# High parts first, remainders last: the order of the split float32 passes in a DLRM attention kernel

## The chip, the cores and the metric

The kernel runs on one core of one Trainium2 chip. The metric is the device time of one execution in microseconds. Before the change, three runs gave a median of 1209.66 us (1209.4 to 1213.44).

## What is computed

Each of 1024 samples has 33 embeddings of 128 numbers, gathered from 33 tables by `ids`. All 528 pairs of different fields are multiplied elementwise, and an attention over the pairs weighs them:

```
e = stack of 33 gathered rows                      # 1024 x 33 x 128
row, col = triu_indices(33, k=1)                   # 528 pairs
inner = e[:, row] * e[:, col]                      # 1024 x 528 x 128
fm = relu(einsum('bpd,ad->bpa', inner, attn_W) + attn_b)
scores = einsum('ba,bpa->bp', gnn_feature, fm)
attn = softmax(scores, axis=1)
attn_output = einsum('bp,bpd->bd', attn, inner) * 100.0
h = concat([gnn_feature, attn_output, gnn_feature], axis=1)
y = relu(relu(h @ W_top1 + b_top1) @ W_top2 + b_top2) @ W_top3
```

All is float32. The large product is that with `attn_W`, 128 x 128 for each of 1024 x 528 pairs.

## The kernel before

**Tiling.** Four samples make a set, so there are 256 sets. A set has 4 x 528 = 2112 columns of pairs, with the 128 embedding numbers on the partitions. VectorE makes them in one product (`product`, L409) into one of three buffers of `x`. TensorE multiplies them by `attn_W` in two halves, A and B, of three chunks of 352 columns each; a chunk fills one PSUM bank. Each half has a slot of three banks, and two slots take turns. ACT turns each half into `fm` with a relu (L557), and TensorE makes the scores from `fm` (`score`, L739), 16 matmuls a set.

**The split.** A float32 matmul is slow, so only the first of the six chunks is multiplied plainly (L697). The other five (1760 columns) are split in two float32r parts. The high part is minus the pair values, rounded: ACT makes its first 1408 columns (`make_high`, L565), VectorE its last 352 (`end_high`, L416). The remainder `low` is the pair values plus that. VectorE makes its first 1056 or 1232 columns (`remainder`, L423). For the others a DMA from SP's queue copies the pair values into `low` (`copy_end`, L258), and a DMA from POOL's queue adds the high part to them in flight (`end_remainder`, L335); POOL waits for the copy, for VectorE's and for ACT's high part before it issues that. Each chunk then gets three passes into its bank: high part with minus the rounded weights (L687), high part with minus the weights' remainder (L688), remainder with the rounded weights (L689).

**Semaphores.** `high_made`: ACT's high part. `end_high_made`: VectorE's. `low_made`: VectorE's remainder. `end_made`: landing of the accumulating DMA, one semaphore for each of three buffers of the split. `main_done`: one half has been multiplied; relus, and the reuse of `x`, `high` and `low`, wait for it.

**Order.** Every engine has its order written out by hand. TensorE, for each pair of sets e and e + 1: half A of e; every fourth set a side job (transposes of the next gathered block L769, weighted sums of an earlier one L755); scores of the two sets before; half B of e; halves A and B of e + 1. ACT: relu B of e - 1; high part of e + 1; relu A of e; side copies; high part of e + 2; relu B of e; relu A of e + 1. VectorE: product and last high chunk of e + 2; remainder of e + 1; sums; product of e + 3; remainder of e + 2; last high chunk of e + 3. POOL: for each set the accumulating DMA, then the gather of a set nine further on. Every 32 sets there is a softmax, with work on VectorE and ACT between these. After the last set come the last weighted sums and the dense layers.

**The waits around the change.** In half A TensorE waits for a free slot and for the products, multiplies the plain chunk, and waits for `low_made`. Chunks 1 and 2 follow with three passes each. In half B it waits for a free slot, gives chunk 3 its three passes (its parts are from ACT and VectorE), waits for `end_made`, and gives chunks 4 and 5 theirs.

Of the kernel before, what the change touches and what calls it, by code (L numbers as in the profile page):

```python
# [10 lines left out]
def dlrm_tower_kernel(nc, gnn_t, ids_cols, table_base, table, w_top1, b_top1, w_top2, b_top2, w_top3, attn_w_t,  # L11
# [29 lines left out]
    CHUNK = HALF // 3  # L41
    PLAIN = CHUNK
    SPLIT = 2 * HALF - PLAIN
    BY_ACT = SPLIT - CHUNK
    X_RING, SPLIT_RING, FM_RING = 3, 3, 3
# [14 lines left out]
    with ExitStack() as ctx:  # L60
        def sb(name, shape, dt=fp32):
            return ctx.enter_context(nc.sbuf_tensor(name, shape, dt))

        def sem(name):
            return ctx.enter_context(nc.semaphore(name))
# [8 lines left out]
        high = sb("high", [P, SPLIT_RING, SPLIT], fp32r)  # L74
        low = sb("low", [P, SPLIT_RING, SPLIT], fp32r)
# [30 lines left out]
        main_psum = ctx.enter_context(nc.psum_tensor("main_psum", [P, 6, 512], fp32))  # L106
# [27 lines left out]
        high_made = sem("high_made")  # L134
        low_made = sem("low_made")
        end_high_made = sem("end_high_made")
# [46 lines left out]
        def slot(kind, n):  # L183
            return 3 * (turn_of[kind, n] % 2)
# [31 lines left out]
        def formed(s):  # L216

            return s + 2

        def split(s):  # L220

            return s - WHOLE + 1
# [5 lines left out]
        def split_uses(s):  # L228

            return len(range(WHOLE + (s - WHOLE) % SPLIT_RING, s + 1, SPLIT_RING))  # L230
# [437 lines left out]
        def _(pe):  # L668
            def free_slot(n):

                if n < 2:
                    return
                kind, i = turns[n - 2]
                if kind != "S":
                    pe.wait_ge(relu_done, 2 * i + (1 if kind == "A" else 2))
                    return
                if side_block(i) is not None:
                    pe.wait_ge(fields_copied, SIDE_COPIES * side_block(i))
                if side_last(i) is not None:
                    pe.wait_ge(last_copied, side_last(i) + 1)  # L680
                if side_final(i) is not None:
                    pe.wait_ge(final_multiplied, side_final(i) + 1)

            def passes(s, c, to):
                cols = slice(CHUNK * c - PLAIN, CHUNK * (c + 1) - PLAIN)
                h, l = high[:, s % SPLIT_RING, cols], low[:, s % SPLIT_RING, cols]
                nc.tensor.matmul(to, minus_w_high[:, :], h, start=True, stop=False)  # L687
                nc.tensor.matmul(to, minus_w_low[:, :], h, start=False, stop=False)  # L688
                return nc.tensor.matmul(to, attn_w_high[:, :], l, start=False, stop=True)  # L689

            def main_a(s):
                free_slot(turn_of["A", s])
                pe.wait_ge(product_ready, formed(s) if s > 0 else 1)
                at = slot("A", s)
                whole = 3 if s < WHOLE else 1
                for c in range(whole):
                    last = nc.tensor.matmul(main_psum[:, at + c, 0:CHUNK], attn_w[:, :],  # L697
                                            x[:, s % X_RING, CHUNK * c:CHUNK * (c + 1)], start=True, stop=True)
                if s >= WHOLE:
                    pe.wait_ge(low_made, split(s))  # L700
                    for c in range(1, 3):
                        last = passes(s, c, main_psum[:, at + c, 0:CHUNK])
                last.then_inc(main_done, 1)

            def main_b(s):
                if s > 0:
                    free_slot(turn_of["B", s])
                else:

                    pe.wait_ge(first_copied, 1 + SIDE_COPIES * (BSETS - 2))  # L710
                at = slot("B", s)
                if s < WHOLE:
                    pe.wait_ge(product_ready, formed(s))
                    for c in range(3):
                        last = nc.tensor.matmul(main_psum[:, at + c, 0:CHUNK], attn_w[:, :],
                                                x[:, s % X_RING, HALF + CHUNK * c:HALF + CHUNK * (c + 1)],
                                                start=True, stop=True)
                    last.then_inc(main_done, 1)
                    return
                for c in range(3):  # L720
                    if c == 1:
                        pe.wait_ge(end_made[s % SPLIT_RING], 16 * split_uses(s))
                    last = passes(s, 3 + c, main_psum[:, at + c, 0:CHUNK])
                last.then_inc(main_done, 1)

            def score(s):
# [68 lines left out]
            for e in range(0, SETS, 2):  # L795
                main_a(e)
                if e == 0:
                    transpose_first(2)
                    transpose_first(3)
                m = side_within(e)  # L800
                if m is not None:
                    side(m)
                if e > 0:
                    score(e - 2)
                    score(e - 1)
                main_b(e)
                main_a(e + 1)
                main_b(e + 1)
# [96 lines left out]
```

## Time and profile before

| what | before |
|---|---|
| median of 3 runs | 1209.66 us |
| profiled execution | 1209.88 us |
| its span | 1208.1 us |
| TensorE matmuls busy | 1189.6 us, 98% |
| TensorE weight loads busy | 946.1 us, 78% |
| VectorE busy | 1122.0 us, 93% |
| ACT busy | 987.1 us, 82% |
| POOL busy | 822.7 us, 68% |
| granted TensorE clock | 1.00 of full speed |

Busy time is a union of the recorded durations, and matmuls overlap: each of the split passes is recorded with some 0.32 us, while they start closer together than that. The idle time before an instruction is put down to what released it. PEld is TensorE's weight load, which runs beside the matmul before; each pass has one. The span is that of the profiled execution from first to last instruction.

### The profile page before, as it was taken

The page shows a single profiled execution, that of the slowest core. Times are in us where ns is not written, and L with a number is a line of the kernel's source. Part 1 is how long each engine was busy: PE and PEld are TensorE (multiplying, and loading weights), DVE is VectorE, ACT ScalarE, POOL GpSimd, SP SyncE. Part 2 cuts the span into 40 slices and gives each one's busy share as a digit, 9 for nine tenths or more (in the row PEclk, how much of TensorE's full clock was granted, in tenths as well). Part 3 has the DMA queues.
Part 4 walks back from the last instruction along what each step waited for, and adds up shares of the span by engine and source line. Part 5 has one row for each costly group of instructions (what it writes and reads, how often), then busy time and mean ns, then how long its engine had stood idle before and what let it go on. Part 6 is the DMA issues. An engine that isn't in the chain of part 4 may idle for free.

```text
span 1208.1 us, 24664 instructions
## 1 busy us (share of the span) xinstructions
PE 1189.6 (98%) x9378; PEld 946.1 (78%) x9378; DVE 1122.0 (93%) x952; ACT 987.1 (82%) x1049; POOL 822.7 (68%) x654
## 2 busy tenths in 40 slices
PE   8999999999999999999999999999999999999999
PEld 6777777787788887887777887787877877788866
DVE  6899999999999999999999999999999999999953
ACT  5888898888888888788878889788888888888864
POOL 8877868676687675877668776877767677577300
PEclk9999999999999999999999999999999999999999
DMA  4667576565765667565666566665576565766520
GB/s 110 167 159 166 136 173 158 141 143 144 167 159 140 138 163 167 135 149 142 157 161 147 131 146 172 148 149 139 137 179 148 135 145 144 172 147 144 135 46 1
DMA packets 114350, 173.26 MB, mean 143 GB/s; under 512 B 43701, under 2 KB 44474, under 8 KB 114234
## 3 DMA queue, kind: packets, MB, share of 16 engines
q0 software_dynamic: 45024, 91.59, 40.0%
q1 hardware_dynamic: 69066, 80.11, 19.7%
q8 instruction: 75, 1.23, 0.4%
q14 instruction: 41, 0.34, 0.1%
q10 hardware_dynamic: 144, 0.00, 0.0%
HBM read 19.34 MB, written 0.00 MB: 16 GB/s over the span
## 4 chain that ended last, share of the span: by engine, by line
PE 74%; DMA 7%; issue 6%; POOL 5%; ACT 4%; DVE 3%; SPq 0%; DVEq 0%; POOLq 0%; ACTq 0%
PE main_psum L687 15%; PE scores_psum L739 15%; PE main_psum L689 13%; PE main_psum L688 13%; PE main_psum L697 10%; DMA low<-high 6%; PE main_psum L755 4%; POOL emb L304 3%; PE main_psum L836 2%; ACT high L565 2%; PE main_psum L769 2%; DVE x L409 2%; POOL low L335 1%; DMA low<-x 1%; ACT fm L557 1%
## 5 line engine op out<-in xcount | busy, mean ns | idle before, releaser
L557 ACT ACTIVATE fm<-main_psum,attn_bias 128x1056 f32<-128x1056 f32 x512 | 583.6, 1140 | 181.2 <-PE main_psum L689 178.9
L409 DVE TENSOR_TENSOR x<-fields 128x2112 f32<-128x2112 f32 (+1 forms) x257 | 601.2, 2340 | 2.2 <-ACT fields L581 1.9
L304 POOL DMA_INDIRECT emb<-table,index x256 | 516.8, 2019 | 67.9 <-issue 58.7
L687 PE MATMUL main_psum<-high,minus_w_high 128*128 128x352 f32 x1270 | 495.1, 390 | 12.7 <-DMA low<-high 8.9
L335 POOL DMA_DIRECT2D low<-high x254 | 238.8, 940 | 265.3 <-ACT high L565 205.6
L689 PE MATMUL main_psum<-low,attn_w_high 128*128 128x352 f32 x1270 | 412.3, 325 | 0.0
L688 PE MATMUL main_psum<-high,minus_w_low 128*128 128x352 f32 x1270 | 411.7, 324 | 0.0
L423 DVE TENSOR_TENSOR low<-x,high 128x1232 fp32r<-128x1232 f32 (+1 forms) x254 | 354.0, 1394 | 30.8 <-ACT high L565 27.2
L565 ACT ACTIVATE high<-x 128x1408 fp32r<-128x1408 f32 x254 | 349.9, 1377 | 2.4 <-DVE x L409 2.4
L687 PEld LDWEIGHTS main_psum<-high,minus_w_high 128*128 128x128 f32 x1270 | 239.5, 189 | 105.8 <-issue 29.3
L688 PEld LDWEIGHTS main_psum<-high,minus_w_low 128*128 128x128 f32 x1270 | 239.6, 189 | 26.2
L739 PE MATMUL scores_psum<-fm,gnn_col 128*32 128x264 f32 x4096 | 254.4, 389 | 0.0
L689 PEld LDWEIGHTS main_psum<-low,attn_w_high 128*128 128x128 f32 x1270 | 239.1, 188 | 0.0
L697 PE MATMUL main_psum<-x,attn_w 128*128 128x352 f32 x520 | 204.6, 476 | 0.1
L739 PEld LDWEIGHTS scores_psum<-fm,gnn_col 128*32 128x32 f32 x4096 | 120.4, 110 | 93.2 <-issue 14.6
L416 DVE TENSOR_SCALAR high<-x 128x352 fp32r<-128x352 f32 x254 | 96.9, 381 | 13.8 <-DVE x L409 0.5
L697 PEld LDWEIGHTS main_psum<-x,attn_w 128*128 128x128 f32 x520 | 86.3, 189 | 13.2 <-ACT fm L557 0.4
L327 POOL COPY gnn_col<-gnn 128x16 f32<-128x16 f32 x64 | 71.5, 1116 | 0.0
L755 PE MATMUL main_psum<-diag,emb 128*128 128x132 f32 x480 | 64.2, 277 | 0.2 <-ACT fm L557 0.2
L755 PEld LDWEIGHTS main_psum<-diag,emb 128*128 128x128 f32 x480 | 59.0, 191 | 2.0 <-issue 1.5
L431 DVE TENSOR_TENSOR weighted<-main_psum,fields 128x528 f32<-128x528 f32 x60 | 42.1, 701 | 18.4 <-PE main_psum L755 18.3
L436 DVE TENSOR_REDUCE attn_out<-weighted 128x16 f32<-128x528 f32 x64 | 45.0, 703 | 2.2
(69 smaller groups left out, 365.1 us busy)
## 6 DMA issues: line engine op xcount, KB each, us to landing
low<-x SPq DMA_DIRECT2D x192, 264.0 KB
low<-high POOLq DMA_DIRECT2D x192, 264.0 KB
low<-x SPq DMA_DIRECT2D x62, 352.0 KB
low<-high POOLq DMA_DIRECT2D x62, 352.0 KB
emb<-table,index POOLq DMA_INDIRECT x256, 2.6
diag<-normed_t SPq DMA_DIRECT2D x112, 33.0 KB
w<-w_top SPq DMA_DIRECT2D x3, 256.0 KB, 3.8
gnn<-gnn_t SPq DMA_DIRECT2D x1, 512.0 KB, 3.5
```

Source lines behind the costliest of these rows:

```text
L304: nc.gpsimd.indirect_dma_start(out=emb[:, n % EMB_RING, v, :], out_offset=None, in_=table, in_offset=bass.IndirectOffsetOnAxis(ap=index[:, ...
L335: nc.gpsimd.dma_start(out=low[:, s % SPLIT_RING, by_dve(s):SPLIT].bitcast(fp32), in_=high[:, s % SPLIT_RING, by_dve(s):SPLIT].bitcast(fp32 ...
L409: nc.vector.tensor_tensor(to.rearrange("p (g k i) -> p g k i", g=rows, k=SHIFTS), left, right, ALU.mult).then_inc(product_ready, 1)
L423: nc.vector.tensor_tensor(low[:, s % SPLIT_RING, 0:by_dve(s)], x[:, s % X_RING, PLAIN:PLAIN + by_dve(s)], high[:, s % SPLIT_RING, 0:by_dve ...
L557: nc.scalar.activation(fm[:, s % FM_RING, HALF * part:HALF * (part + 1)].rearrange("p (c n) -> p c n", c=3), main_psum[:, at:at + 3, 0:CHU ...
L565: nc.scalar.activation(high[:, s % SPLIT_RING, 0:BY_ACT], x[:, s % X_RING, PLAIN:PLAIN + BY_ACT], ACT.Copy, scale=-1.0).then_inc(high_made, 1)
L687: nc.tensor.matmul(to, minus_w_high[:, :], h, start=True, stop=False)
L688: nc.tensor.matmul(to, minus_w_low[:, :], h, start=False, stop=False)
L689: return nc.tensor.matmul(to, attn_w_high[:, :], l, start=False, stop=True)
L697: last = nc.tensor.matmul(main_psum[:, at + c, 0:CHUNK], attn_w[:, :], x[:, s % X_RING, CHUNK * c:CHUNK * (c + 1)], start=True, stop=True)
L739: last = nc.tensor.matmul(scores_psum[TSETS * g:TSETS * (g + 1), c, 0:BANKED], gnn_col[:, n % 2, v, g, :], fm[:, s % FM_RING, cols], start ...
L755: last = nc.tensor.matmul(banks[:, v // 2, at:at + MOVING], emb[:, n % EMB_RING, v, :], diag[:, t % DIAG_RING, :, :].rearrange("p g i -> p ...
```

## The change

The function `passes`, which issued the three passes of one chunk, is divided in two: `high_passes` issues the two passes with the high part, `low_pass` the one with the remainder. In half A, after the plain chunk, TensorE waits for `high_made`, issues the four high passes of chunks 1 and 2, waits for `low_made`, and issues the two remainder passes. In half B it issues the two high passes of chunk 3, waits for `end_high_made`, issues the four of chunks 4 and 5, then the remainder pass of chunk 3, waits for `end_made`, and issues the last two. The plain chunks, the first two sets (not split), the scores and all other engines' programs are as before.

```diff
-            def passes(s, c, to):
-                cols = slice(CHUNK * c - PLAIN, CHUNK * (c + 1) - PLAIN)
-                h, l = high[:, s % SPLIT_RING, cols], low[:, s % SPLIT_RING, cols]
+            def high_passes(s, c, to):
+                h = high[:, s % SPLIT_RING, CHUNK * c - PLAIN:CHUNK * (c + 1) - PLAIN]
                 nc.tensor.matmul(to, minus_w_high[:, :], h, start=True, stop=False)
                 nc.tensor.matmul(to, minus_w_low[:, :], h, start=False, stop=False)
+
+            def low_pass(s, c, to):
+                l = low[:, s % SPLIT_RING, CHUNK * c - PLAIN:CHUNK * (c + 1) - PLAIN]
                 return nc.tensor.matmul(to, attn_w_high[:, :], l, start=False, stop=True)
...
                 if s >= WHOLE:
+                    pe.wait_ge(high_made, split(s))
+                    for c in range(1, 3):
+                        high_passes(s, c, main_psum[:, at + c, 0:CHUNK])
                     pe.wait_ge(low_made, split(s))
                     for c in range(1, 3):
-                        last = passes(s, c, main_psum[:, at + c, 0:CHUNK])
+                        last = low_pass(s, c, main_psum[:, at + c, 0:CHUNK])
                 last.then_inc(main_done, 1)
...
                 for c in range(3):
                     if c == 1:
+                        pe.wait_ge(end_high_made, split(s))
+                    high_passes(s, 3 + c, main_psum[:, at + c, 0:CHUNK])
+                for c in range(3):
+                    if c == 1:
                         pe.wait_ge(end_made[s % SPLIT_RING], 16 * split_uses(s))
-                    last = passes(s, 3 + c, main_psum[:, at + c, 0:CHUNK])
+                    last = low_pass(s, 3 + c, main_psum[:, at + c, 0:CHUNK])
                 last.then_inc(main_done, 1)
```

## Rows read from the trace of the kernel before

**Rows 1.** Page, part 1: busy us, share of the span, instructions of each engine.
```profile
span 1208.1 us, 24664 instructions
...
PE 1189.6 (98%) x9378; PEld 946.1 (78%) x9378; DVE 1122.0 (93%) x952; ACT 987.1 (82%) x1049; POOL 822.7 (68%) x654
```

**Rows 2.** Page, part 4: the chain that ended last, by engine.
```profile
PE 74%; DMA 7%; issue 6%; POOL 5%; ACT 4%; DVE 3%; SPq 0%; DVEq 0%; POOLq 0%; ACTq 0%
```

**Rows 3.** Waits: who waited for whom, us in total, times, longest us.
```profile
ACT fm L557 <- PE main_psum L689: 178.9, 338, 1.9
...
PEld main_psum L687 <- ACT fm L557: 28.9, 66, 1.1
DVE low L423 <- ACT high L565: 27.2, 63, 2.5
...
PEld main_psum L687 <- DMA low<-high: 16.0, 25, 1.7
...
PE main_psum L687 <- DMA low<-high: 8.9, 15, 1.4
...
PEld main_psum L687 <- DVE low L423: 4.3, 5, 2.0
```

**Rows 4.** Timeline of matmuls, undisturbed half B: start us, duration us, what.
```profile
591.33 0.32 PE L688 MATMUL main_psum<-high,minus_w_low 128*128 128x352 f32 x1
591.49 0.32 PE L689 MATMUL main_psum<-low,attn_w_high 128*128 128x352 f32 x1
591.65 0.32 PE L687 MATMUL main_psum<-high,minus_w_high 128*128 128x352 f32 x1
591.81 0.33 PE L688 MATMUL main_psum<-high,minus_w_low 128*128 128x352 f32 x1
```

**Rows 5.** Timeline of matmuls, a disturbed half B; idle us in brackets.
```profile
603.04 0.33 PE L689 MATMUL main_psum<-low,attn_w_high 128*128 128x352 f32 x1
604.80 0.43 PE L687 MATMUL main_psum<-high,minus_w_high 128*128 128x352 f32 x1 [1.43 <-DMA low<-high]
605.07 0.33 PE L688 MATMUL main_psum<-high,minus_w_low 128*128 128x352 f32 x1
```

**Rows 6.** Timeline of weight loads: those that waited for the DMA.
```profile
39.77 0.19 PEld L687 LDWEIGHTS main_psum<-high,minus_w_high 128*128 128x128 f32 x1 [1.25 <-DMA low<-high]
...
604.80 0.19 PEld L687 LDWEIGHTS main_psum<-high,minus_w_high 128*128 128x128 f32 x1 [1.73 <-DMA low<-high]
...
885.69 0.19 PEld L687 LDWEIGHTS main_psum<-high,minus_w_high 128*128 128x128 f32 x1 [0.81 <-DMA low<-high]
```

**Rows 7.** Timeline of ACT ahead of the disturbed half.
```profile
596.45 1.13 ACT L557 ACTIVATE fm<-main_psum,attn_bias 128x1056 f32<-128x1056 f32 x1
597.48 1.37 ACT L565 ACTIVATE high<-x 128x1408 fp32r<-128x1408 f32 x1
```

**Rows 8.** Timeline of POOL, the DMA of that set.
```profile
599.43 0.91 POOL L335 DMA_DIRECT2D low<-high  x1 [2.84 <-ACT high L565]
```

**Rows 9.** Timeline of weight loads: those that waited for the remainder.
```profile
20.46 0.19 PEld L687 LDWEIGHTS main_psum<-high,minus_w_high 128*128 128x128 f32 x1 [1.98 <-DVE low L423]
...
108.51 0.19 PEld L687 LDWEIGHTS main_psum<-high,minus_w_high 128*128 128x128 f32 x1 [0.74 <-DVE low L423]
```

**Rows 10.** Waits from 60 to 115 us.
```profile
PEld main_psum L687 <- DVE low L423: 2.3, 4, 0.7
DVE low L423 <- ACT high L565: 1.7, 2, 1.4
...
PEld main_psum L687 <- DMA low<-high: 1.6, 4, 0.7
```

**Rows 11.** Timeline of matmuls in a side job.
```profile
587.72 0.60 PE L769 MATMUL main_psum<-ident,emb 128*128 128x128 f32 x4
588.15 1.06 PE L755 MATMUL main_psum<-diag,emb 128*128 128x132 f32 x8
```

**Rows 12.** Busy us by stretch: PE, PEld, DVE, ACT, POOL, clock, DMA share, GB/s.
```profile
25.00:1166.00 1141.00, 1129.34 (x9048) 905.44 (x9041) 1090.36 (x909) 956.18 (x987) 802.58 (x634) 1.00 0.63 150
```

## The prediction

> **What bounds the kernel now.** I read the page's busy shares first, then the waits by total, then stretches of the timeline, because two engines look full. TensorE is busy for 98% and VectorE for 93% of the span [rows 1]. Neither figure is a proof: matmuls overlap, and an engine can be busy behind another. The chain that ended last gives TensorE 74%, DMA 7%, POOL 5%, ACT 4% and DVE 3% [rows 2]. So the loop mostly runs at TensorE's own pace. The idle times say how far from its pace it is [rows 3]. VectorE waits 27.2 us (63 times) for ACT's high parts. So it has some slack, and it goes by ACT, which goes by TensorE (ACT waits 178.9 us for the third pass). TensorE's weight loads stand still for 16.0 us (25 times) until a `low<-high` DMA lands, and for 4.3 us (5 times) until VectorE's remainder is there. (The row of the matmuls themselves, 8.9 us in 15, tells parts of the same standstills and is not added.) These 20.3 us are the only waits that this change can touch. The 28.9 us for ACT's relu are for a free output slot and stay.
>
> One undisturbed set shows the pace [rows 4]: in the B half nine passes start 0.16 us apart (591.33, 591.49, 591.65 ...), then the plain float32 product, then six passes of the A half. The wait for the DMA stands ahead of the pass that starts at 591.65, and it costs nothing when the data is there. A disturbed set shows the loss [rows 5]: the pass after 603.04 should start at 603.20 and starts at 604.80, and the one after it follows at 0.27 us where 0.16 is normal. That is 1.60 + 0.11 = 1.71 us; the weight load's idle time before it reads 1.73 [rows 6]. So that idle time can be taken as time lost.
>
> Where it comes from: the set that stalled is odd. Its high part can be made by ACT only after the relu of the B half of the set two before: relu at 596.45, high from 597.48 [rows 7]; POOL issues the accumulating DMA at 599.43 [rows 8], and TensorE can go on at 604.80, while it asked at 603.20. This path starts at TensorE and ends at TensorE. TensorE's work between is fixed, and what the change does is to make it longer.
>
> **What the change adds and removes.** Matmuls, weight loads, bytes, DMAs, VectorE, ACT and POOL programs: none more, none less. Per set two more waits and another order of the same passes.
>
> Half B before: three passes, wait for the DMA, six passes. After: six passes with the high parts, the remainder of the first chunk, wait for the DMA, two remainders. The wait stands behind 7 passes where it stood behind 3: four passes of 0.162 us [rows 4], 0.65 us later. Half A before: wait for VectorE's remainder, six passes. After: wait for ACT's high part, four passes, wait for the remainder, two passes: again 0.65 us later. The end of each half, which starts ACT's relu and frees the buffers, is where it was if nothing stalls.
>
> What goes, wait by wait. Of the 25 DMA waits nine are over 0.78 us (0.65 plus 0.13 that a stopped weight load shows beyond the delay of the matmul): 1.25, 0.83, 1.55, 0.79, 0.80, 1.73, 0.88, 1.06 and 0.81 us, sum 9.70 (the first, the longest and the last of the nine are [rows 6]). Each loses 0.65, together 5.85 us. The other sixteen (16.0 - 9.7 = 6.3 us) go whole. That is 12.15 us. Of the waits for the remainder, 1.98 us loses 0.65, and 0.35, 0.61, 0.74 and 0.62 go whole (first and fourth of the five: [rows 9]): 2.97 us. Sum of what can go: 15.1 us.
>
> What is late next. In half B a standstill is replaced by work, so TensorE runs ahead against engines that did not go by it. For the odd-set path this gives nothing back: relu, high and DMA start from TensorE and move with it. For VectorE it does. From 60 to 115 us TensorE waits 2.3 us for VectorE and 1.6 us for DMAs, while VectorE itself idles 1.7 us [rows 10]. So of 3.9 us there at most about 1.7 can be won for good; 2.2 come back. In the rest VectorE idles for 27.2 - 1.7 = 25.5 us, against 11 us won, but in many small waits; I take another 1.4 us as given back. Net 15.1 - 3.6 = 11.5 us.
>
> The two added waits. The wait for the high part can't bind where the remainder's didn't, since VectorE makes the remainder from it. The wait for VectorE's last high chunk can't bind either: POOL waits for the same one before it issues the DMA, and the landing takes microseconds more. Met waits are free at the place of today's DMA wait [rows 4]: pitch 0.16 on both sides. Lower bound 0, and no gain: nothing is removed with them. Upper bound is a stop of the weight load at each, 0.11 us [rows 5], so 508 x 0.11 = 56 us. I take 0, by the nearest row.
>
> Changing banks. Before, 3 passes stayed in a bank; now 2, then one each: five more changes per set, 1270. The pass at 591.65 goes to a new bank at 0.16 us, as the ones at 591.33 and 591.49 in the same bank. In the eight `L755` matmuls two banks alternate by twos and they take 1.06 us, (1.06 - 0.28) / 7 = 0.11 each, as four `L769` in one bank, (0.60 - 0.27) / 3 = 0.11 [rows 11]. Lower bound 0 (no row is faster for staying or leaving), upper bound 1270 x 0.11, that 0.11 again being the restart, 140 us; I take 0.
>
> Loading the same weights three times running in half B has no row with this shape. `L769` loads new weights each time and the loads keep their pace; a second load of equal weights can be bounded by a load of 0.19 us that is hidden behind passes now [rows 4 and 6], and by nothing. I take 0, as no instruction is left out.
>
> On the order of banks the Trainium skill has a rule that speaks against this ("TensorE: Matmul & The Clock Gate", "A second HAM failure mode: psum-queue depth-cycling"): going round the banks in each iteration leaves small idle spots between groups, and the clock falls to its lower level again and again. By that rule the time would go up; it is the fourth rival below. The granted clock here is 1.00 over the loop although banks are already changed every third pass [rows 12].
>
> The sum: profiled execution 1209.88 us (span 1208.1 and 1.8 around it) - 11.5 = 1198.4. Its time is 0.2 above the median 1209.66, so I forecast **1198 us**, a ratio of 0.990.
>
> **Rivals.**
> (a) VectorE takes over. For it: busy 1090 of the loop's 1141 us [rows 12], 96%, and the stretch of [rows 10]. Against it: 27 us of its own waits and few waits of TensorE for it. If it takes back two thirds of the 15.1, the gain is 5 us: 1205 us.
> (b) More comes than the waits' sum: without disturbances ACT's relus are earlier too and part of the 28.9 us [rows 3] goes. With a sixth of those, 5 us more: 1193. Against it: those relus follow TensorE's own halves at a fixed distance.
> (c) Slower: a wait inside a run of passes keeps the next weight load from being fetched ahead. Place: the inner waits of halves A and B. Price 0.11 us each, 508 of them more, less the gain: 1198 + 56 = 1254. It decides from about a fifth of them (11.5 / 56). For it: after a wait that really stopped, the pitch is 0.27. Against it: the met wait at 591.65. The Trainium skill says that TensorE pulls weight loads ahead of matmuls in flight ("TensorE: Matmul & The Clock Gate", "Step-by-step: what each phase is for"). The loads before met waits in the trace agree.
> (d) Slower by the clock: the new order leaves small gaps and the clock goes to 1.2 GHz in part of the loop. At the upper level a pass takes 352 / 2.4 GHz = 0.147 of the 0.162 us; at the lower one, estimated from this, 0.31. A tenth of 3810 passes would cost 56 us: again near 1250. Against it: clock 1.00 throughout, and the change shortens gaps.
> (e) It doesn't do what it says: DMAs land later still as TensorE comes earlier, since their 63% share [rows 12] is contention and not TensorE's path. No change: 1208.
>
> **How the numbers follow.** Forecast 0.62 (1194 to 1203.5), (a) 0.19, (b) 0.07, (c) 0.05, (d) 0.01, (e) 0.06. The measurement of this kernel tells about 0.5%, 6 us. Faster, under 1203.6: all of the forecast, (b) and a tenth of (a): 0.71. Same, 1203.6 to 1215.7: the rest of (a) and all of (e): 0.23. Slower: 0.06. Range 1192 to 1209.
>
> **What would show it.** After: the DMA waits of the loads under 5 us in total, with perhaps nine left, and of these the longest about 1.1 us; waits for VectorE's remainder near 1.5 us; passes 0.16 apart across the new waits and bank changes; clock 1.00. Wrong if the pitch at an inner wait is 0.27 (c), if waits for VectorE's remainder grow beyond 8 us (a), or if the DMA waits stay near 16 us (e).

## The result and the profile after

The changed kernel runs in 1201.66 us (median of 4 runs, 1201.3 to 1202.25) against 1210.96 us for the kernel before in the same comparison (1209.4 to 1213.44). The ratio is 0.9928, 95% interval 0.9915 to 0.9941. By this ratio the change is worth 8.7 us; the two medians differ by 9.3. Three later comparisons on three chips gave the kernel before as 1208.1 to 1208.9 us, and in the last of them the changed kernel stood at 1200.69 us, ratio 0.9940 (0.9926 to 0.9955). So the gain is some 7 to 9 us. (Of all runs told of here, one of the new order with the old waits fell into a slow state, 1451.25 us at a mean granted clock of 0.753, and is left out.) Forecast were 11.5 us and a time of 1198 us, in a range of 1192 to 1209.

The profiled execution took 1201.92 us, and its span is 8.0 us shorter than before. Parts 1 and 4 of the page of the changed kernel:

```profile
span 1200.1 us, 24664 instructions
...
PE 1188.6 (99%) x9378; PEld 945.8 (79%) x9378; DVE 1121.4 (93%) x952; ACT 987.1 (82%) x1049; POOL 824.4 (69%) x654
...
PE 86%; DVE 4%; issue 3%; ACT 3%; DMA 2%; POOL 1%; DVEq 0%; POOLq 0%; ACTq 0%
```

The same work is done in less time: busy times are as in [rows 1] within 2 us. The chain that ended last is 86% TensorE instead of 74, and its DMA part fell from 7% to 2% [rows 2].

The waits of the changed kernel that answer to [rows 3] (who waited for whom: us in total, times, longest). High passes are now L686 and L687, the remainder pass is L691:

```profile
ACT fm L557 <- PE main_psum L691: 169.7, 338, 1.8
...
PEld main_psum L686 <- ACT fm L557: 29.4, 69, 0.9
...
DVE low L423 <- ACT high L565: 20.0, 57, 2.5
...
PEld main_psum L691 <- DMA low<-high: 3.2, 5, 1.4
```

The DMA waits fell from 16.0 to 3.2 us and from 25 to 5. VectorE's own waits fell from 27.2 to 20.0 us. The row of 29.4 us put down to ACT's relu stayed, but most of it is no wait for an output slot, as the prediction took it to be. Before the change 58 of its 66 idle times are 0.42 us long and stand right behind the scores, and so are the 69 that have no releaser (`issue`). These 58 come to 24.6 us of the 28.9; after the change it is 62 of 69. One of either kind, weight loads of the kernel before:

```profile
88.91 0.19 PEld L687 LDWEIGHTS main_psum<-high,minus_w_high 128*128 128x128 f32 x1 [0.42 <-ACT fm L557]
...
591.06 0.19 PEld L687 LDWEIGHTS main_psum<-high,minus_w_high 128*128 128x128 f32 x1 [0.42 <-issue]
```

Timeline of the changed kernel's matmuls (start us, duration us, what), first a half B whose data is there, then one whose DMA is late:

```profile
595.16 0.43 PE L686 MATMUL main_psum<-high,minus_w_high 128*128 128x352 f32 x1
595.42 0.32 PE L687 MATMUL main_psum<-high,minus_w_low 128*128 128x352 f32 x1
595.58 0.33 PE L686 MATMUL main_psum<-high,minus_w_high 128*128 128x352 f32 x1
595.75 0.32 PE L687 MATMUL main_psum<-high,minus_w_low 128*128 128x352 f32 x1
595.91 0.32 PE L686 MATMUL main_psum<-high,minus_w_high 128*128 128x352 f32 x1
...
599.27 0.32 PE L691 MATMUL main_psum<-low,attn_w_high 128*128 128x352 f32 x1
600.67 0.59 PE L691 MATMUL main_psum<-low,attn_w_high 128*128 128x352 f32 x2 [1.07 <-DMA low<-high]
```

The pass at 595.58 stands behind the new wait for VectorE's last high chunk and goes to a new bank, and so does the one at 595.91: both start 0.16 us after their forerunners, as in [rows 4]. The late half is the set of [rows 5]. There TensorE lost 1.60 us before the next matmul; here the matmul that should start at 599.43 starts at 600.67, 1.24 us late.

### The profile page after: what moved, and what is told of

Its sections match the earlier page's. It is cut to its first block, busy times and chain, and to the rows that moved or that the text cites. A ratio compares the mean times of both kernels' runs of the same rounds, so it can differ in the third digit from the quotient of the medians.

```text
span 1200.1 us, 24664 instructions
## 1 busy us (share of the span) xinstructions
PE 1188.6 (99%) x9378; PEld 945.8 (79%) x9378; DVE 1121.4 (93%) x952; ACT 987.1 (82%) x1049; POOL 824.4 (69%) x654
## 4 chain that ended last, share of the span: by engine, by line
PE 86%; DVE 4%; issue 3%; ACT 3%; DMA 2%; POOL 1%; DVEq 0%; POOLq 0%; ACTq 0%
PE scores_psum L748 18%; PE main_psum L686 17%; PE main_psum L691 15%; PE main_psum L687 15%; PE main_psum L699 12%; PE main_psum L764 4%; DVE x L409 2%; PE main_psum L845 2%; PE main_psum L778 2%; DMA low<-high 1%; POOL emb L304 1%; ACT high L565 1%; ACT fm L557 1%; ACT weights L598 1%; DVE low L423 0%
## 5 line engine op out<-in xcount | busy, mean ns | idle before, releaser
L686 PE MATMUL main_psum<-high,minus_w_high 128*128 128x352 f32 x1270 | 492.7, 389 | 1.2 <-ACT fm L557 0.6
L687 PE MATMUL main_psum<-high,minus_w_low 128*128 128x352 f32 x1270 | 410.1, 324 | 0.0
L686 PEld LDWEIGHTS main_psum<-high,minus_w_high 128*128 128x128 f32 x1270 | 239.1, 188 | 85.4 <-ACT fm L557 29.4
L691 PE MATMUL main_psum<-low,attn_w_high 128*128 128x352 f32 x1270 | 289.3, 324 | 2.3 <-DMA low<-high 1.9
L687 PEld LDWEIGHTS main_psum<-high,minus_w_low 128*128 128x128 f32 x1270 | 239.8, 189 | 26.9
L691 PEld LDWEIGHTS main_psum<-low,attn_w_high 128*128 128x128 f32 x1270 | 218.6, 188 | 4.3 <-DMA low<-high 3.2
L699 PE MATMUL main_psum<-x,attn_w 128*128 128x352 f32 x520 | 207.1, 481 | 1.2 <-issue 1.1
L327 POOL COPY gnn_col<-gnn 128x16 f32<-128x16 f32 x64 | 75.1, 1174 | 0.0
```

## Experiments

Three questions were open: whether the place of the waits alone makes the gain, what the new order of passes itself costs, and why 11.5 us of expected gain came out as 7 to 9. Each experiment was timed beside the kernel before on the same chip; there were three chips, so runs of different ones are compared by their ratios.

**Half B alone and half A alone.** The first takes half A back to the old order:

```diff
-                    pe.wait_ge(high_made, split(s))
-                    for c in range(1, 3):
-                        high_passes(s, c, main_psum[:, at + c, 0:CHUNK])
                     pe.wait_ge(low_made, split(s))
                     for c in range(1, 3):
+                        high_passes(s, c, main_psum[:, at + c, 0:CHUNK])
                         last = low_pass(s, c, main_psum[:, at + c, 0:CHUNK])
```

> Half A as before the change, half B as after. Theory W (only the place of the two data waits counts, and nearly all of the gain is the DMA wait moved four passes later in half B): about 1202 to 1203, gain 7.5 to 8.5 us of the change's 8.7; weight loads' waits for the DMA about 3.4 us, for the remainder about 4.3 us as before. Rival A (the earlier start of half A's high passes brings a good part, by keeping TensorE ahead everywhere): at least 3 us slower than the changed kernel, 1205 or more. Rival P (the new order itself is paced faster or slower): passes start at another distance than 0.162 us in half B.

The second does the same in half B and leaves half A changed.

> Half A as after the change, half B as before. Theory W: about 1209 to 1210, gain under 1.5 us; the waits for the remainder fall from 4.3 us to about 1, those for the DMA stay near 16 us. Rival A: gain of 3 us or more, 1207 or less. If the fall of the clock at 22 to 29 us in the changed kernel comes from half A's order, it is here too.

Half B alone: 1201.28 us, ratio 0.9935 (0.9921 to 0.9950). Half A alone: 1208.42 us, ratio 1.0004 (0.9994 to 1.0015), nothing. Their waits, first of half B alone, then of half A alone:

```profile
PEld main_psum L686 <- DVE low L423: 4.1, 6, 2.0
...
PEld main_psum L691 <- DMA low<-high: 3.6, 5, 1.4
```

```profile
PEld main_psum L686 <- DMA low<-high: 13.4, 27, 1.4
...
PEld main_psum L691 <- DVE low L423: 0.7, 1, 0.7
```

Half A's order takes the waits for the remainder from 4.1 to 0.7 us (another 0.7 us, once, is now a wait for ACT's high part), and the time doesn't show it: at most 0.7 us of gain lie in the interval. All of the gain that the runs can tell is half B's. A second thing stands in these rows: in the old order of half B the DMA waits are 13.4 us here and 12.9 us in the next experiment, where the one execution that the prediction read had 16.0.

**The new order with the old waits.** All passes as in the changed kernel, but the remainder's wait ahead of half A's high passes and the DMA's wait after three passes of half B:

```diff
+                    pe.wait_ge(low_made, split(s))
                     for c in range(1, 3):
                         high_passes(s, c, main_psum[:, at + c, 0:CHUNK])
-                    pe.wait_ge(low_made, split(s))
...
                 for c in range(3):
                     if c == 1:
                         pe.wait_ge(end_high_made, split(s))
-                    high_passes(s, 3 + c, main_psum[:, at + c, 0:CHUNK])
+                    nc.tensor.matmul(to, minus_w_high[:, :], h, start=True, stop=False)
+                    if c == 1:
+                        pe.wait_ge(end_made[s % SPLIT_RING], 16 * split_uses(s))
+                    nc.tensor.matmul(to, minus_w_low[:, :], h, start=False, stop=False)
```

> The changed order of the passes in both halves, but both data waits where they stood before: the remainder's ahead of all six passes of half A, the DMA's after three passes of half B; the wait for the last high chunk stays after two. Theory W: as the kernel before, 1210 to 1211, DMA waits near 16 us. Rival P (order of passes, banks or repeated weights give the gain): as the changed kernel, near 1202. Rival C (each extra inner wait costs up to 0.11 us): 254 more waits than before, up to 28 us slower than before.

1208.47 us, ratio 1.0000 (0.9989 to 1.0010). With the order, the bank changes and 254 more waits than before, but without their displacement, nothing is won or lost. L732 is the second high pass here:

```profile
PEld main_psum L732 <- DMA low<-high: 12.9, 26, 1.6
...
PEld main_psum L686 <- DVE low L423: 4.1, 5, 2.0
```

**A new bank with each pass.** In both halves the first high passes of all chunks, then the second ones, then the remainders:

```diff
-                    high_passes(s, 3 + c, main_psum[:, at + c, 0:CHUNK])
+                    nc.tensor.matmul(to(c), minus_w_high[:, :], h(c), start=True, stop=False)
+                for c in range(3):
+                    nc.tensor.matmul(to(c), minus_w_low[:, :], h(c), start=False, stop=False)
```

> The changed kernel with every pass in another bank than the one before it: all first high passes, then all second ones, then the remainders; waits after the same number of passes but the one for the last high chunk, after one pass. Two or three bank changes more in each half, some 760 to 1016 in all, and equal weights in each run of passes. Theory W: 1201 to 1202.5, pitch 0.162 us. Rival (a bank change costs something, and hides a loss in the changed kernel): at 0.01 us each 8 to 10 us slower.

1199.64 us, ratio 0.9928 (0.9914 to 0.9942), the changed kernel's. By the edit there are 1270 bank changes more (two in half A, three in half B of 254 sets), and not 760 to 1016 as expected. Their cost is nothing within the interval of 1.7 us either way, and so is that of equal weights in a row.

**How the time goes with the wait's place.** The changed order with the DMA's wait at the very start of half B:

```diff
+                pe.wait_ge(end_made[s % SPLIT_RING], 16 * split_uses(s))
                 for c in range(3):
...
-                    if c == 1:
-                        pe.wait_ge(end_made[s % SPLIT_RING], 16 * split_uses(s))
                     last = low_pass(s, 3 + c, main_psum[:, at + c, 0:CHUNK])
```

> The changed kernel with the wait for the DMA ahead of all passes of half B, 7 passes earlier than in the changed kernel and 3 earlier than in the kernel before. Theory W: from the landings in the trace before, 49 of 254 sets would wait 30.6 us in all, against 25 and 11.8 us after three passes; with the restart after each and the held plain chunks that no longer show, 12 to 19 us slower than the kernel before, ratio 1.010 to 1.016. Rival (the supply moves with TensorE and takes most of it up): under 5 us slower than the kernel before.

1221.3 us, ratio 1.0097 (1.0081 to 1.0112), 12.4 us slower than the kernel before (11.7 by the ratio). That is just at the lower end of what was expected. And the other end, no wait of TensorE for the DMA. The kernel leaves out the remainders of chunks 4 and 5 and takes chunk 3's in their place; not shown are the added waits of SP, VectorE and ACT for the landing:

```diff
-                    if c == 1:
-                        pe.wait_ge(end_made[s % SPLIT_RING], 16 * split_uses(s))
-                    last = low_pass(s, 3 + c, main_psum[:, at + c, 0:CHUNK])
+                    last = low_pass(s, 3, main_psum[:, at + c, 0:CHUNK])
```

> The changed kernel with no wait of TensorE for the accumulating DMA: the remainder passes of chunks 4 and 5 read chunk 3's remainder instead of their own (that part of the computation is left out), the DMAs still run, and the reuse of their buffers waits for their landing on SP, VectorE and ACT. Theory W: the last 3.4 us of DMA waits go, and some come back as held plain chunks: 2 to 3 us faster than the changed kernel, ratio 0.990 to 0.991. Rival (DMA landings limit more than their direct waits show): 5 us or more faster.

1198.06 us, ratio 0.9911 (0.9896 to 0.9926). So with the wait behind 0, 3, 7 passes and not at all the ratio is 1.0097, 1.0000, 0.9928 to 0.9940, and 0.9911. The first 0.49 us of later waiting bring 12 us, the next 0.65 us bring 7 to 9, and all that is left brings some 3. The waits are spread (before the change from 0.17 to 1.73 us), so each step catches fewer of them.

**The first sets.** The prediction counted some 5.5 us of removable waits before set 23, and in the two traces 0.5 us came of them. Here the old order stays up to set 23, in half A as in half B:

```diff
+    HEAD = 24
...
+                if s < HEAD:
+                    for c in range(3):
+                        if c == 1:
+                            pe.wait_ge(end_made[s % SPLIT_RING], 16 * split_uses(s))
+                        high_passes(s, 3 + c, main_psum[:, at + c, 0:CHUNK])
+                        last = low_pass(s, 3 + c, main_psum[:, at + c, 0:CHUNK])
+                else:
```

> The order before for sets 2 to 23, the changed order from set 24 on. The sum of the prediction took some 5.5 us of the removable waits from sets up to 22. Theory H (the head gives nothing, because VectorE's products and the first gathers and memsets of POOL set its pace): same as the changed kernel within 1 us, ratio about 0.993. Rival (the head's gain is real and was eaten by the 6.8 us at half clock in the changed kernel's trace): this one is 3 to 5 us slower than the changed kernel in its best runs, ratio 0.996 to 0.997.

1203.22 us, ratio 0.9954 (0.9940 to 0.9968), between the two expectations and nearer to the rival. It was run again, beside the changed kernel.

> The changed order from set 24 on, once more, now beside the changed kernel on one chip. If the head gives something (theory G, from the first run's 0.9954 against 0.9928): 2 to 4 us slower than the changed kernel. If that difference was one of chips or of the clock's fall in the first 35 us (theory H): within 1 us of it.

> The changed kernel as it is, to stand on one chip beside the others: ratio 0.9925 to 0.9935, 1200 to 1201.5.

1201.78 us and 0.9947 (0.9933 to 0.9962) against 1200.69 us and 0.9940 (0.9926 to 0.9955). The head gives 1 us in this pair. The intervals overlap, and 0 and 3 us both stay possible. The traces point between: the plain chunk of set 22 starts at 109.38 to 111.06 us in four traces whose first sets have half B's new order and whole relus (mean 110.3), and at 111.32 to 112.73 us in the five with the old one (mean 112.3).

**The next limit.** In the trace after, plain chunks are sometimes held up. Timeline of the changed kernel, the plain chunk (two matmuls each) of an odd and of the next even set, then the weight load of the latter and ACT's relu before it:

```profile
741.76 0.75 PE L699 MATMUL main_psum<-x,attn_w 128*128 128x352 f32 x2
742.09 0.60 PE L686 MATMUL main_psum<-high,minus_w_high 128*128 128x352 f32 x1
...
744.34 0.65 PE L691 MATMUL main_psum<-low,attn_w_high 128*128 128x352 f32 x3
744.92 0.86 PE L699 MATMUL main_psum<-x,attn_w 128*128 128x352 f32 x2
745.34 0.59 PE L686 MATMUL main_psum<-high,minus_w_high 128*128 128x352 f32 x1
```

```profile
743.73 1.14 ACT L557 ACTIVATE fm<-main_psum,attn_bias 128x1056 f32<-128x1056 f32 x1
...
744.91 0.30 PEld L699 LDWEIGHTS main_psum<-x,attn_w 128*128 128x128 f32 x2 [0.23 <-ACT fm L557]
```

From the plain chunk to the next pass it is 0.33 us in the odd set and 0.42 us in the even one, and the matmul's row has no idle time. The slot of the even set's half A is free when the relu of the half A before has ended, here at 743.73 + 1.14 = 744.87 us; half B between them is nine passes of 0.162 us long, which this relu only just fits into. The weight load begins right behind the relu, and not one pass ahead of its matmul. To see whether this is the wait, that relu was split, and the plain chunk waits for the first part alone:

```diff
+                if kind == "A" and s % 2 == 1:
+                    nc.scalar.activation(out[:, 0:1, :], main_psum[:, at:at + 1, 0:CHUNK], ACT.Relu,
+                                         bias=attn_bias[:, 0:1]).then_inc(first_chunk, 1)
+                    nc.scalar.activation(out[:, 1:3, :], main_psum[:, at + 1:at + 3, 0:CHUNK], ACT.Relu,
+                                         bias=attn_bias[:, 0:1]).then_inc(relu_done, 1)
+                    return
...
-                free_slot(turn_of["A", s])
+                if early:                      # even sets
+                    pe.wait_ge(first_chunk, s // 2)
...
+                if early:                      # behind the plain chunk
+                    free_slot(n)
```

> The changed kernel; the relu of half A of each odd set is split in two (first chunk, other two), and the plain chunk of the next set's half A waits for the first part alone. Theory S (the plain chunk's second pass starts 0.39 us after the first instead of 0.295 in 114 sets because it waits for the relu that frees its slot, 11.8 us in all): the held plain chunks fall from 114 to nearly none, and unless the wait moves to the next pass the time falls by up to 8 to 10 us, to about 0.985; ACT's extra fixed time, about 0.2 us on 127 relus, costs little. Rival M (it moves: the passes behind the plain chunk wait for the second part, which ends 0.1 to 0.2 us later than the whole relu did): no gain, or up to 10 us slower. Rival N (it is no wait for the relu but a cost of the float32 form): holds stay at 114.

1191.78 us, ratio 0.9857 (0.9841 to 0.9873): 8 us and more faster than the changed kernel, whose ratios are 0.9928 and 0.9940. Matmuls grouped by shape, busy us and mean ns of the plain chunks: before, after, and with the split relu:

```profile
L697 PE MATMUL main_psum<-x,attn_w 128*128 128x352 f32 x520 | 204.6, 476 | 0.1
```

```profile
L699 PE MATMUL main_psum<-x,attn_w 128*128 128x352 f32 x520 | 207.1, 481 | 1.2 <-issue 1.1
```

```profile
L712 PE MATMUL main_psum<-x,attn_w 128*128 128x352 f32 x520 | 195.4, 458 | 1.3 <-issue 1.3
```

The hold is a wait for the relu: it was 204.6 - 195.4 = 9.2 us before the change, and the change made it 11.7. It goes with half B's order: of 264 pairs of matmuls 92 to 95 are held (the second starts over 0.345 us behind the first, where 0.295 is normal) in the three traces with the old order in all sets and whole relus, and 113 to 116 in the four with the new one. That a TensorE which no longer waits for DMAs comes to the slot earlier would explain it, but was not tested by itself. Without it DMA waits grow to 7.5 us (its row stands below), and still most of the gain stays.

The same split with the old order of passes shows whether the two limits cover each other:

> The order of passes before the change, with the relu of half A of odd sets split in two and the plain chunk of the next set waiting for its first part. Theory T (two limits of TensorE that cover for each other: late DMAs in half B and the relu that frees the slot): the 90 held plain chunks (9.1 us) go, but TensorE then meets more late DMAs after three passes; DMA waits grow from 13 to 16 us to 20 us or more, and the gain is 3 to 6 us, less than the 8 to 9 us the split brought on the changed kernel; ratio 0.995 to 0.9975. Rival I (the two are independent): the gain is 8 us as on the changed kernel, ratio 0.993.

1199.85 us, ratio 0.9934 (0.9919 to 0.9949). The DMA waits are 15.0 us, not 20. Theory T falls, and the rival holds: the two gains are nearly independent, 0.9934 x 0.9940 = 0.9874 against 0.9857 for both.

Last, half B's relu of even sets was split as well, in the same way and with a semaphore of its own:

> The changed kernel with the relu split in half A of odd sets and in half B of even sets; half B of the odd set starts its first chunk after the first part of the latter. In the trace with half A's split alone the first pass of half B of odd sets comes about 0.17 us late (118 idle times put down to nothing, 50.6 us, where the changed kernel has 65 with 28.0). Theory S2 (that is the same wait one slot on): these idle times fall back to about 65 and the time falls by 2 to 6 us below the split of half A alone, 1186 to 1190. Rival D (VectorE, now 94% busy, and the DMAs are the next limit; ACT pays 0.2 us for each split): no gain or a loss of up to 3 us, 1191 to 1195.

1188.24 us, ratio 0.9836 (0.9819 to 0.9853), the fastest of all, though its interval overlaps that of half A's split alone (0.9841 to 0.9873). The expectation was right in time and partly wrong in the place. Waits with half A's split alone, then with both:

```profile
PEld main_psum L694 <- issue: 50.6, 118, 0.9
...
DVE low L424 <- ACT high L573: 13.1, 27, 2.4
...
PEld main_psum L699 <- DMA low<-high: 7.5, 12, 1.5
```

```profile
DVE low L425 <- ACT high L575: 9.8, 20, 2.4
...
PEld main_psum L701 <- DMA low<-high: 3.5, 8, 0.7
```

The 118 idle times of 50.6 us in all are there with both splits too. All but one are the 0.42 us after the scores again. There are 127 of these in each of the traces before, after, with one split and with both; what changes is how many the list puts down to a relu. It was a misreading to take them for waits. What went are late first passes in half B of odd sets, from eight with 3.8 us in all to one with 0.2 us, and half of the DMA waits; 1.3 us came new ahead of chunk 4, where TensorE now waits for the rest of the slot. VectorE's own waits are down to 9.8 us of a 1186.4 us span, with 27.2 before: it is close behind.

## Why the prediction came out as it did

Direction and mechanism were right, and the time lay in the stated range, 3.7 us above the forecast. The forecast gain of 11.5 us was too large against 8.7 (and 7.4 in the second comparison). It was the sum of two terms: the waits that go were sized rightly for the trace it read, what comes back was put at less than half. By its own steps:

- *What bounds the kernel: TensorE, with late DMAs in half B.* Right. The wait moved alone (half B alone) brings the gain; everything else of the change without it brings 1.0000.
- *What goes, wait by wait.* Right in size for the execution read: 12.15 us of the DMA waits were to go, 16.0 - 3.2 = 12.8 went. Five remain where nine were expected, 3.2 us where 3.85 were.
- *That execution as the measure of the kernel.* Too large. Half B's old order has 13.4 and 12.9 us of such waits in two other traces and 15.0 in a third (that one with the split relu). The loop as a whole tells the same: from the plain chunk of set 22 to that of set 255 it was 1049.9 us in the execution read, 1045.8 and 1046.0 in the first two of the others, and 1040.5 to 1042.4 in six traces with half B's new order there. So 1 to 3 us of the expected gain were waits of one execution, and it was 4 us long in this stretch.
- *The remainder's waits, 2.97 us.* The waits went (4.3 us became 0.7, and 0.7 for the high part), the time did not: half A alone has ratio 1.0004.
- *What is late next.* The mis-sized term, and the step that failed: 3.6 us were to come back, and from the 12.8 us of DMA waits and some 3 of the remainder's to a span 8.0 us shorter it is 8. Up to set 22 the waits fell from 7.4 to 1.4 us for a gain of 0.5, so 5.5 came back there, where 2.2 were expected; behind it 2.3 came back, where 1.4 were. The prediction looked at VectorE, and took the row of ACT's relu (28.9 and 29.4 us) for waits for a slot that stay, though 24.6 us of it are no waits. The real wait for a slot was in a place of which the list tells little: plain chunks of even sets hold for the relu, and 2.5 us came back there (207.1 against 204.6 us busy). Rival (b) had waits for a slot shrink; these grew.
- *The head.* Sets up to 22 were to give about 3 us net. In the two traces the plain chunk of set 22 starts at 111.32 us before and 110.80 us after, 0.5 us; that of the last set at 1161.17 and 1153.23, 7.9 us. Where it went is told below. Measured by itself the head's share is 1 us in the pair on one chip and some 2 us in the traces, and not settled.
- *Added waits and bank changes at nothing.* Right within 1.3 and 1.7 us: the old waits with the new order give 1.0000, and a bank change at each pass gives 0.9928. Rival (c) falls with these. The Trainium skill's rule on going round the banks ("TensorE: Matmul & The Clock Gate", "A second HAM failure mode: psum-queue depth-cycling") does not show here: the experiment with most bank changes had a granted clock of 1.000 in its profiled execution. Rival (d) was near zero for the loop, though a fall of the clock did come, in the head.
- *Rival (a), VectorE takes over.* Not in the loop. It waited 20.0 us after the change, and two later steps took 12 us more out of the kernel.

Where the head's gain went in this trace: matmuls of the changed kernel at the first side job,

```profile
22.94 1.08 PE L778 MATMUL main_psum<-ident,emb 128*128 128x128 f32 x4 [1.87 <-DMA emb<-table,index]
```

and busy times and granted clock of the changed kernel in short stretches (columns as in [rows 12]), then those of the kernel before:

```profile
20.00:25.00 5.00, 2.74 (x19) 1.57 (x22) 1.95 (x3) 3.41 (x6) 4.56 (x6) 0.72 0.61 137
25.00:30.00 5.00, 5.00 (x38) 3.19 (x31) 4.88 (x3) 1.43 (x2) 4.40 (x4) 0.59 0.76 184
30.00:60.00 30.00, 30.00 (x231) 24.19 (x230) 27.11 (x22) 26.21 (x28) 27.02 (x20) 1.00 0.70 168
```

```profile
20.00:25.00 5.00, 3.34 (x38) 2.30 (x42) 2.34 (x4) 3.54 (x6) 4.56 (x6) 1.00 0.61 134
25.00:30.00 5.00, 4.23 (x28) 3.35 (x21) 4.96 (x4) 3.03 (x3) 4.40 (x4) 1.00 0.77 187
```

The wait for the remainder in the first split set is gone, but behind it the side job waits until 22.94 us, where it started at 22.89 us before. Nothing is won by being early there. Then the clock is at its lower level, 1.2 GHz, for part of 20 to 30 us. TensorE had stood idle for 1.87 us before. TensorE is full from 25 to 30 us, and it comes to the plain chunk of set 3 at 29.83 us instead of 26.93; by set 10 it has caught up (58.60 and 58.50), because the kernel before has waits there that it doesn't have.

Another 1.4 us go at set 17. Its half A takes over the slot of a side job, and that slot is free only when VectorE has copied `last_t` out of it (L447). Timeline of the changed kernel:

```profile
87.09 2.02 DVE L416 TENSOR_SCALAR high<-x 128x352 fp32r<-128x352 f32 x1
...
87.85 1.05 POOL L370 MEMSET normed<- 128x1056 f32 x1
...
90.37 0.28 DVE L447 COPY last_t<-main_psum 128x128 f32<-128x128 f32 x1
...
90.72 0.30 PEld L699 LDWEIGHTS main_psum<-x,attn_w 128*128 128x128 f32 x2 [1.38 <-issue]
```

VectorE's high part takes 2.02 us here, where its median is 0.34, and POOL's clearing of `normed` falls into it. So it is in the seven traces with half B's new order in the first sets (the high part 2.0 us each time, the wait 0.8 to 1.5 us); in the six traces with the old order there the clearing falls on another high part, which takes 0.85 us, and TensorE doesn't wait. That the two engines hinder each other is read from this coincidence; no run moves the clearing.

## What to carry to other kernels

Where one matmul group needs data from several producers, put the wait for the latest right ahead of the first pass that reads it, and issue everything else of the group first; met waits between passes cost nothing here, nor did the order of banks. What this brings is read from how late the data comes in each case (here 25 waits and their lengths), and it shrinks with each step. After that look at waits that leave no idle time in the rows, as a mean duration that differs between sets: here the next limit was a slot freed by one long relu, and splitting that relu gave as much again.

## What the runs showed beyond that

- A wait can hide in the recorded duration: the second matmul of a float32 pair that is held by a semaphore shows as 0.86 us for the pair in place of 0.75, and neither the list of waits nor an idle time names all of it.
- The fall of the clock in the head comes and goes between executions: it is in the traces with half B changed alone (0.66 from 30 to 35 us) and with half A changed alone (0.76 from 25 to 30 us), and not in those of the kernel before and of the new bank with each pass. Of 23 runs of the kernel before in one comparison, 8 had a mean granted clock of 1.000 and took 1207.2 us on average; 15 had 0.997 or 0.999 and took 1208.9. In another comparison, on another chip, the four with 1.000 took 1208.9 us and the five with less 1208.7. So the 1.7 us of the first may be the price of the fall, but that is not shown; the kept traces show the fall between 20 and 35 us, and the other runs have only their mean.
